# Pairwise bilinear products: another order of the field couples and of the transposes between them

### What is the reference?

```python
xi = x[:, i_idx, :]
xj = x[:, j_idx, :]
return jnp.einsum('bpe,pef->bpf', xi, W) * xj
```

### What does the change do?

The four smallest couples (11, 10, 9, 8), which stood in a row behind couple 3, are placed behind couples 0, 1, 2 and 3. Couples 4 to 7 then run upward instead of downward. The next tile's twelve transposes, two groups of eight and four before, become four groups of three, one behind each small couple. The weights lie in memory and are loaded in the new order, the last two chunks of the store change places, and the second tile of x is loaded on SyncE's queue behind the second part of the weights.

```diff
-W_ORDER = [0, 1, 2, 3, 11, 10, 9, 8, 7, 6, 5, 4]
+W_ORDER = [0, 11, 1, 10, 2, 9, 3, 8, 4, 5, 6, 7]
...
-    CHUNKS = [(0, 4), (4, 8), (16, F - 1), (12, 16), (8, 12)]
+    CHUNKS = [(0, 4), (4, 8), (16, F - 1), (8, 12), (12, 16)]
     chunk_first = [min(first_step[i // 2] for i in range(*c)) for c in CHUNKS]
-    chunk_last = chunk_first[1:] + [STEPS]
-
-    FIRST_CHUNKS = [[(0, 2), (2, 4)], [(4, 6), (6, 8)], [(16, F - 1)], [(14, 16), (12, 14)], [(10, 12), (8, 10)]]
-    W_PARTS = [(0,), (1,), (2,), (3,), (11, 10, 9, 8), (7, 6), (5, 4)]
-    AHEAD = {first_step[11]: (1, 0, (0, 8)), first_step[10]: (1, BANK, (8, 12))}
+    FIRST_CHUNKS = [[(0, 2), (2, 4)], [(4, 6), (6, 8)], [(16, F - 1)], [(8, 10), (10, 12)], [(12, 14), (14, 16)]]
+    W_PARTS = [(0,), (11, 1), (10, 2), (9, 3), (8, 4), (5, 6), (7,)]
+    AHEAD = {first_step[11]: (1, 0, (0, 3)), first_step[10]: (1, BANK, (3, 6)),
+             first_step[9]: (1, BANK, (6, 9)), first_step[8]: (1, BANK, (9, 12))}
...
         def groups_before(tile):
-            return (tile - 1) * 2 + len(OWN)
+            return (tile - 1) * len(AHEAD) + len(OWN)
...
                 sp.dma_start(w_sb[:, a:b], w[:, a:b]).then_inc(w_loaded[n], 16)
+                if n == 1:
+                    sp.dma_start(x_sb[1][:], x_tiles[1]).then_inc(x_loaded[1], 16)
...
-                    for t in range(1, AHEAD_LOADS):
+                    for t in range(2, AHEAD_LOADS):
                         load_x(t, t)
...
-                        pe.wait_ge(xt_ready, groups_before(tile) + 2)
+                        pe.wait_ge(xt_ready, groups_before(tile) + len(AHEAD))
```

### What does the profiler show before the change?

How to read it: one execution, slowest core, us unless ns; L and a number is a source line. 1 busy time by engine, 2 the same in 40 slices (tenths; PEclk the granted TensorE clock), 3 DMA queues, 4 the chain that set the end, 5 groups by cost and what they waited for, 6 DMA issues and landing times.

```text
span 772.7 us, 8850 instructions
## 1 busy us (share of the span) xinstructions
PE 675.2 (87%) x3648; PEld 343.9 (45%) x3648; DVE 677.9 (88%) x992; ACT 52.6 (7%) x66; POOL 0.7 (0%) x6
## 2 busy tenths in 40 slices
PE   5898889998899988889988989888989888999884
PEld 3444444444444444444444444444444444444441
DVE  3888988888988889988899888889888899888994
ACT  1000000000000000000000000000000000000000
POOL 0000000000000000000000000000000000000000
PEclk9999999999999999999999999999999999999998
DMA  9999999999999999999999999999999999999988
GB/s 363 411 430 433 422 424 431 430 424 431 420 421 429 426 426 421 424 424 429 425 423 423 417 420 425 421 414 415 416 423 423 404 405 385 416 380 381 387 375 360
DMA packets 29417, 319.87 MB, mean 414 GB/s; under 512 B 3265, under 2 KB 3265, under 8 KB 12993
## 3 DMA queue, kind: packets, MB, share of 16 engines
q1 hardware_dynamic: 24624, 294.14, 90.5%
q10 hardware_dynamic: 4752, 25.17, 8.0%
HBM read 29.88 MB, written 289.41 MB: 413 GB/s over the span
## 4 chain that ended last, share of the span: by engine, by line
DVE 51%; DMA 27%; PE 18%; issue 2%; DVEq 0%; ACT 0%
DVE out_sb L257 51%; DMA out_dram<-out_sb 27%; PE slot L197 15%; PE slot L179 3%; DMA x_sb<-x_dram 1%; ACT xt_sb L143 0%; DVEq L251 0%; DVEq L72 0%
## 5 line engine op out<-in xcount | busy, mean ns | idle before, releaser
L257 DVE TENSOR_TENSOR out_sb<-slot,x_sb 128x704 f32<-128x704 f32 (+14 forms) x992 | 677.9, 743 | 86.1 <-PE slot L197 80.3
L197 PE MATMUL slot<-w_sb,xt_sb 64*128 64x288 f32 (+11 forms) x3264 | 624.7, 484 | 80.7 <-DVE out_sb L257 59.6
L197 PEld LDWEIGHTS slot<-w_sb,xt_sb 64*128 64x128 f32 x3264 | 302.2, 186 | 401.3 <-DVE out_sb L257 324.6
L143 ACT COPY xt_sb<-slot 128x512 f32<-128x512 f32 x65 | 51.3, 789 | 677.6 <-PE slot L179 674.7
L179 PE MATMUL slot<-identity,x_sb 128*128 128x128 f32 x384 | 57.0, 286 | 6.0 <-DMA x_sb<-x_dram 6.0
L179 PEld LDWEIGHTS slot<-identity,x_sb 128*128 128x128 f32 x384 | 41.7, 143 | 15.9 <-issue 13.8
L143 ACT ACT_TABLE_LOAD x1 | 1.3, 1283 | 1.7 <-PEq L280 1.7
L171 POOL TENSOR_SCALAR_AFFINE_SELECT identity<-identity 128x128 f32<-128x128 f32 x1 | 0.3, 293 | 0.2 <-POOL identity L169 0.2
L169 POOL MEMSET identity<- 128x128 f32 x1 | 0.2, 205 | 0.3 <-POOLq L280 0.3
L280 POOL MEMSET const-bfloat16-1.0<- 128x1 bf16 x1 | 0.1, 101 | 0.0
L280 POOL MEMSET const-uint8-127<- 128x1 uint8 x1 | 0.1, 101 | 0.0
## 6 DMA issues: line engine op xcount, KB each, us to landing
out_dram<-out_sb SPq DMA_DIRECT2D x31, 2752.0 KB, 16.8
out_dram<-out_sb SPq DMA_DIRECT2D x31, 2240.0 KB, 17.1
out_dram<-out_sb SPq DMA_DIRECT2D x31, 1728.0 KB, 16.3
out_dram<-out_sb SPq DMA_DIRECT2D x31, 1216.0 KB, 16.3
out_dram<-out_sb SPq DMA_DIRECT2D x32, 896.0 KB, 16.4
x_sb<-x_dram ACTq DMA_DIRECT2D x31, 768.0 KB, 11.1
out_dram<-out_sb SPq DMA_DIRECT2D x1, 1440.0 KB, 10.1
out_dram<-out_sb SPq DMA_DIRECT2D x1, 1312.0 KB, 12.1
```

The costliest lines, as they stand in the source:

```text
L143: nc.scalar.copy(xt_sb[buf][:, m0:m1].rearrange("p m b -> p (m b)"), slots[slot][:, at:at + (m1 - m0) * P]).then_inc(xt_ready, 1)
L197: done = nc.tensor.matmul(*half[b], start=True, stop=True)
L257: nc.vector.tensor_tensor(out_sb[:, o:o + jn * E].rearrange("p (k c) -> p k c", k=banks), slot[:, 0:banks, 0:width], x_sb[buf][:, xj:xj + ...
```

### What were the times without the change?

| | before |
|---|---|
| time, median of 3 runs | 775.11 us (774.76 to 776.05) |
| profiled execution | 774.58 us, span 772.7 us |
| TensorE matmul busy | 675.2 us (87%) |
| VectorE busy | 677.9 us (88%), 992 products |
| VectorE idle before its products | 86.1 us, of it 80.3 us until matmuls ended |
| ScalarE busy | 52.6 us (7%) |
| DMA | 319.87 MB, mean 414 GB/s |
| chain that ended last | VectorE 51%, DMA 27%, TensorE 18% |
| store of fields 16 to 22 (896 KB) | 16.4 us from issue to landing, median |

### What happened to the run time?

The kernel now needs 10.9% more time.

The changed kernel takes 859.68 us (median of 4 runs, 856.96 to 861.67) against 774.93 us before: a ratio of 1.109, 95% interval 1.106 to 1.113, or 84.7 us more. The profiled execution took 858.11 us with a span of 856.3 us. The direction of the loss and its place, behind the small couples, were forecast, but 824 us and the range up to 834 us were too low.

A forecast was written before the change was run, and what follows sets the result against it. The prediction took the alternation of TensorE and VectorE to set the pace: 774.93 us before, plus 46 us of added idle time over 31 tiles, plus 3 us for the store's stall and the start, gave 824 us, range 806 to 834 us.

The forecast's parts named there:

- The main cause of the outcome: Steps behind couples 11, 10, 9 and 8: matmuls of 6.28 us, covering products 2.75 us, VectorE idle about 3.5 us.
- Idle time rises from 2.24 to some 3.7 us, 1.5 us a tile, 46 us over 31 tiles.: VectorE's waits for matmuls in each tile: from 2.24 us to about 3.7 us, costing 46 us over 31 tiles.
- The fifth gap, before couple 0: At the tile's end, couple 7 before the next tile's couple 0: VectorE idles about 0.2 us more.
- The spread transposes hide under long products and remove little else: Next tile's transposes, spread behind the small couples: hidden under long products, removing little else; no size of their own.
- The store that comes back too early: Store of fields 16 to 22: wanted back after about 12 us, lands in 16.4 us, stalls VectorE some 4 us once.
- the other start: The changed start of the kernel: 3 us taken for it together with the one stall on the store.
- The opposite case: TensorE fills gaps, transfers hold tiles with input loads at 23.4 us, last seven gain 1.2 us each: 767 us; faster 0.08.

### Why was the prediction wrong?

**The main cause of the outcome, forecast and confirmed.** The prediction said that the new order opens gaps: a step's matmuls start only when the products of the step two before are done, so they are covered by the products of the step just before, and behind a small couple those are too short. With the order alone changed the kernel took 845.4 us, 70.9 of the 84.7 us that were lost. With half the matmuls of the steps behind the small couples left out, the gaps there shrank by 2.02 us and the tile by 2.05 us, with all products, stores and waits in place. Seen from VectorE, the old order let each short step be followed by one only a little longer (gaps of 2.24 us a tile, the two largest of them, 0.76 and 0.89 us, where the next tile's twelve transposes also stood in TensorE's turn), the new one lets a long one follow four times and once more at the tile's end (4.84 us).

**The step that failed: "Idle time rises from 2.24 to some 3.7 us, 1.5 us a tile, 46 us over 31 tiles."** The measured gaps are 4.84 us. VectorE's busy time in a tile fell from 21.18 us (677.9 / 32) to 20.89 us, so the tile grew by 2.31 us, from 23.42 to 25.73, which is 71.6 us over 31 tiles. It was not the matmul times that were off, but what the small products cover, and when the matmuls start (sums are of unrounded figures):

| step behind the small couple | matmuls to product, predicted / measured us | covering products, own length us | of it behind the products waited for, us | matmuls start behind those, us | gap measured, us |
|---|---|---|---|---|---|
| couple 1 | 1.54 / 1.50 | 0.21 | 0.13 | 0.05 | 1.42 |
| couple 2 | 1.42 / 1.46 | 0.56 | 0.46 | 0.05 | 1.06 |
| couple 3 | 1.30 / 1.28 | 0.82 | 0.73 | 0.05 | 0.60 |
| couple 4 | 2.02 / 2.00 | 1.09 | 1.02 | 0.28 | 1.26 |
| sum | 6.28 / 6.24 | 2.68 | 2.34 | 0.44 | 4.34 |

Matmuls less the products' own length make 3.56 us (the prediction, with 2.75 us for the products, had about 3.5); the gaps hold 0.78 us more. Three things make that up:

- 0.34 us: VectorE begins a product some 0.08 us before the one ahead of it ends (couple 11's at 410.65, where the product ahead ended at 410.73), so the small products cover 2.34 us and not 2.68.
- 0.21 us: from the end of the products that free the slots to the start of the matmuls that waited for them pass 0.05 us in each gap. The prediction timed matmuls from their own start to VectorE's, and so left this handoff out, while the 2.24 us with which it compared was measured and holds all of this.
- 0.23 us: couple 4 starts that much later behind the three transposes of couple 8; with the transposes in their old two groups its gap was 1.03 us.

The fifth gap, before couple 0, was put at 0.2 us and measured 0.50: 1.71 us of matmuls, less the 1.26 us that couple 7's products cover, and the same 0.05 us.

**"The spread transposes hide under long products and remove little else": wrong in part.** Behind couples 11, 10 and 9 they hide. Behind couple 8 they delay couple 4 by 0.23 us a tile. In the old order the same split made the tile 0.48 us longer and the kernel 13.5 us slower, since three transposes then sit in TensorE's turn at four short steps.

**The clock, not forecast.** The prediction took all matmuls at the clock of before (0.996 on the mean). In the changed kernel the mean was 0.976: in seven tiles it fell to 0.50, the 1.2 GHz level, behind the lull at couple 11, where TensorE stood idle twice for 0.7 to 0.8 us, and each of these tiles took 0.9 to 1.2 us longer, 7.0 us together. Filling the lull with three superfluous transposes removed all seven and brought the time down by 6.5 us. Why it was these seven, with the same lull in every tile, stays open. The Trainium skill, TensorE: Matmul & The Clock Gate, section "A second HAM failure mode: psum-queue depth-cycling", describes such a case in a bf16 kernel: small idle gaps between groups of matmuls that cycle through PSUM make the clock swing between its two levels. By that rule the trace agrees: 0.50 and 1.00 within one tile, and no swing between the second and the last tile once the gap ahead of couple 1 was 0.36 us and not 0.69.

**The store that comes back too early, right.** The prediction said that the store of fields 16 to 22 is wanted back after 12 us, lands in 16 us, and stalls VectorE some 4 us once. VectorE waited once, 3.6 us, in the second tile: the store landed 15.4 us after its issue and was wanted after 11.7. Over the whole run its median is 8.0 us. The second tile took 29.84 us, 4.1 us above the usual 25.73 (the clock fell there too, behind the stall); 3 us had been allowed for it and the other start.

**The opposite case did not come up.** It let TensorE fill the gaps, with transfers as the limit: 767 us. Transfers hold 2% of the chain now.

Together: 71.6 us in the usual tile, 7.0 us by the clock, 4.1 us in the second tile make 82.7 of the 84.7 us. The kernel before had itself lost about 2.4 us in tiles above its usual 23.42, so some 4 us are left. Most of it lies in the last tile, which took 26.3 us from its first product to the end of its last, against 22.6 before; the clock fell there too. The start was not taken apart.

### What carries over to other kernels?

Where two engines hand slots to each other two steps deep, write the steps down as a row and sum the larger of "matmuls of this step, with the handoff and whatever else TensorE does in its turn" and "products of the step before" over the row. Neighbours of like length cost little, and a long step behind a very short one costs nearly its whole matmul time (1.42 of 1.50 us behind couple 11). Read both from the trace between ends: the products from the end of the one ahead of them to the end of the last, the handoff from the releasing product's end to the waiting matmul's start. The overlap of products (0.34 us in four gaps) and the handoff (0.21 us) made 0.55 us a tile, 17 of the 36 us by which the estimate fell short. And ask of every new gap whether the clock will stand it.

The Trainium skill, Perfetto Trace Analysis, section "Optimization Strategy", reads a gap that repeats through a stretch of a kernel as a hint that SBUF or PSUM has too few buffers. The repeating gaps of 0.50 to 1.42 us agree with that, as each ends with matmuls that waited for a slot; no run here had more slots to show it.

### What the hardware did that was not expected

More work on TensorE made the kernel faster. Three transposes more a tile, 0.3 us of matmul time in a lull, took 6.5 us off, with the granted clock at 1.00 from the third tile to the last (0.990 on the mean against 0.976). In the kernel with the order alone changed, eight transposes stand at the same place, and none of its tiles after the second was stretched by the clock either, at a mean of 0.993, although TensorE was busy for no larger share of the span (77%, against 78% in the changed kernel, where the slow stretches count longer). So the share of busy time over the span did not tell these kernels apart, while filling the one lull did. The lull alone does not tell it either: it stands in every tile of the changed kernel, and between the second tile and the last the clock fell in seven.
